# Reordering the prologue, the hand-over and the end of a masked attention layer

### Which function is being tuned?

```python
h = jnp.maximum(_layernorm(x, axis=-1), 0.0)      # no gain, no bias, eps 1e-5
q, k, v = h @ Wq.T, h @ Wk.T, h @ Wv.T
mask = adj.T
attn = jax.nn.softmax(jnp.where(mask, q @ k.T, -1e30), axis=1)
attn = jnp.where(mask, attn, 0.0)
out = x + attn @ v
```

### Which lines change?

- Wv is scaled on VectorE before the statistics of group 1, and ten small matmuls whose output nothing reads run while TensorE waits for A.
- The turn of group g+1 stands behind the scores of group g, not ahead of them; hT_lo of a group stands ahead of the reciprocal chain on VectorE. The table of Exp is loaded at group 4.
- GpSimd waits for the second rstd batch before it makes edge biases, and makes them in pairs between V's low halves.
- V's low halves of groups 4 to 7 are made by VectorE straight from PSUM, without the float32 copy by ScalarE. The two accumulators become one tensor of two banks, so a copy of a V group is one instruction of 1024 columns where it was two of 512.
- The low halves of tile 0 and of tile 31 are made by VectorE. For tile 31 the products of the low half of V go into the same columns as the others, and the step that scaled them apart is left out.

The diff, without the declared semaphores, the renamed `acc_ps[par]` and unchanged lines between the parts:

```diff
     EARLY = 2
+    LATE_V = XGROUPS // 2
     GT = 4
...
     BUSY_BEFORE_WEIGHTS = 10
+    BUSY_BEFORE_G = 10
     ACT_CHUNKS = 1
...
         score_ps = [ps(f"score_ps{i}", [P, 2 * BANK]) for i in range(2)]
-        acc_ps = [ps(f"acc_ps{i}", [P, BANK]) for i in range(2)]
+        acc_ps = ps("acc_ps", [P, 2 * BANK])
         g_ps = [ps(f"g_ps{i}", [P, BANK]) for i in range(KC)]
         xT_ps = g_ps
-        a_ps, wvT_ps, norm_ps = acc_ps[0], acc_ps[1], acc_ps[0]
+        a_ps, wvT_ps, norm_ps = acc_ps[:, 0:BANK], acc_ps[:, BANK:2 * BANK], acc_ps[:, 0:BANK]
         total_ps = score_ps[0]
...
 
+        def acc(par):
+            return acc_ps[:, par * BANK:(par + 1) * BANK]
+        def wait_lo(engine, i, g):
+            if is_tile(i, 0):
+                engine.wait_ge(first_lo_ready, g + 1)
+            elif is_last(i):
+                engine.wait_ge(last_lo_ready, g + 1)
+            elif exists(i):
+                engine.wait_ge(lo_ready, PIECES * (i - 1) + g + 1)
+        def biases_made(i, g):
+            pairs = isinstance(i, int) and i < 2 * EARLY
+            return EARLY * (i // EARLY * PIECES + g) + i % EARLY + 1 if pairs else PIECES * i + g + 1
         def piece(t, g):
...
                 wait_alone(sp, edges_loaded, 16 * i)
-                wait_alone(sp, bias_ready, PIECES * (i - 1))
+                if exists(i - 2):
+                    wait_alone(sp, bias_ready, biases_made(i - 2, PIECES - 1))
                 sp.dma_start(edges[par][:, :], rows(adjT, i)).then_inc(edges_loaded, 16)
...
             def turn_lo(i, par, g):
-                wait_alone(sp, lo_ready, PIECES * i + g + 1)
+                wait_lo(sp, i, g)
+                sp.nop(nofuse=True)
                 sp.dma_start_transpose(turned(par, 1, g), piece(p_lo, g)).then_inc(lo_turned[g], 16)
...
 
-            for i in range(EARLY):
-                for g in range(PIECES):
-                    bias_of(i, g)
-            for g in range(XGROUPS):
+            pool.wait_ge(rstd_ready, 2)
+            bias_of(0, 0)
+            bias_of(1, 0)
+            for g in range(LATE_V):
+                if g < PIECES - 1:
+                    bias_of(0, g + 1)
+                    bias_of(1, g + 1)
                 pool.wait_ge(v_read, g + 1)
...
                                    ).then_inc(v_ready, 1)
-                if g % 2 and g < XGROUPS - 1:
-                    bias_of(2, g // 2)
-                    bias_of(3, g // 2)
-            bias_of(2, PIECES - 1)
-            bias_of(3, PIECES - 1)
+            for g in range(PIECES):
+                bias_of(2, g)
+                bias_of(3, g)
 
             def stage(i, r, n):
-                if exists(i):
+                if exists(i) and not is_last(i):
                     for g in range(PIECES):
...
 
-            pool.wait_ge(v_ready, XGROUPS)
-            stage(0, 0, 0)
             stage(1, 1, 0)
...
                            scale=OPERAND_SCALE ** -2).then_inc(wv_norm_ready, 1)
-            batch_std(1)
-            normalise(1, 0, 1)
             def split_first_g_hi(n):
...
                 act.wait_ge(exp_ready, PIECES * i + g + 1)
-                wait_reuse(act, lo_ready, PIECES * (i - 1) + g + 1)
+                wait_lo(act, i - 1, g)
                 wait_reuse(act, hi_turned[g], 16 * i)
...
                 wait_reuse(act, attn_ready, i)
-                act.activation(low_part[:, :], acc_ps[par][:, D:2 * D], ACT.Copy,
+                act.activation(low_part[:, :], acc(par)[:, D:2 * D], ACT.Copy,
                                scale=inv_sums[:, par:par + 1]).then_inc(low_part_ready, 1)
...
                 act.wait_ge(v_ps_ready, g + 1)
-                wait_reuse(act, v_ready, g - 1)
-                for j in range(2):
-                    chunks = slice(g * XG + 2 * j, g * XG + 2 * j + 2)
-                    v_ps = acc_ps[j][:, :].rearrange("p (c d) -> p c d", d=D)
-                    act.activation(vv[:, chunks, 0:D], v_ps, ACT.Copy)
-                    last = act.activation(v_f[g % 2][:, 2 * j:2 * j + 2, :], v_ps, ACT.Copy)
-                last.then_inc(v_read, 1)
+                v_ps = acc_ps[:, :].rearrange("p (c d) -> p c d", d=D)
+                v_hi = vv[:, g * XG:(g + 1) * XG, 0:D]
+                if g < LATE_V:
+                    wait_reuse(act, v_ready, g - 1)
+                    act.activation(v_hi, v_ps, ACT.Copy)
+                    act.activation(v_f[g % 2], v_ps, ACT.Copy).then_inc(v_read, 1)
+                else:
+                    act.activation(v_hi, v_ps, ACT.Copy).then_inc(late_v_hi_ready, 1)
 
...
                 par = r % 2
-                if exists(i - 2):
+                if exists(i - 2) and not is_last(i - 2):
                     if not is_tile(i, EARLY):
...
             split_first_g_hi(0)
-            normalise(1, 1)
             act.wait_ge(wvT_ready, 1)
...
                            ACT.Copy).then_inc(wvT_hi_ready, 1)
-            group_hT_hi(1)
+            batch_std(1)
             split_first_g_hi(1)
-            batch_std(2)
-            normalise(2)
+            normalise(1)
             for g in range(XGROUPS):
-                if 0 < g < XGROUPS - 1:
+                if g < XGROUPS - 1:
                     group_hT_hi(g + 1)
+                if g == 0:
+                    batch_std(2)
                 if g in BATCH_AT:
                     batch_std(BATCH_AT[g])
-                if 0 < g < XGROUPS - 2:
+                if g == 4:
+                    act.preload_act_table(ACT.Exp)
+                if g < XGROUPS - 2:
                     normalise(g + 2)
                 if g == XGROUPS - 1:
-                    act.wait_ge(v_ready, XGROUPS - 1)
-                    act.wait_ge(neg_a_ready, 1)
-                    probabilities(0, 0, 0, 1)
+                    act.wait_ge(v_ready, LATE_V)
+                    probabilities(0, 0, 0, 2)
                 v_hi_of(g)
-            probabilities(0, 0, 1)
+            probabilities(0, 0, 2)
             probabilities(1, 1)
...
 
+            def split_late_v_lo(g):
+                dve.wait_ge(late_v_hi_ready, g - LATE_V + 1)
+                chunks = slice(g * XG, (g + 1) * XG)
+                dve.tensor_tensor(vv[:, chunks, D:2 * D], acc_ps[:, :].rearrange("p (c d) -> p c d", d=D),
+                                  vv[:, chunks, 0:D], ALU.subtract).then_inc(late_v_ready, 1)
             def split_first_g_lo(n):
...
 
-                dve.wait_ge(bias_ready, PIECES * i + g // 2 + 1)
+                dve.wait_ge(bias_ready, biases_made(i, g // 2))
                 dve.wait_ge(scores_ready, EARLY * g + i + 1)
...
 
-                dve.wait_ge(bias_ready, PIECES * i + j + 1)
-                dve.wait_ge(lo_ready, PIECES * (i - 2) + j + 1)
+                dve.wait_ge(bias_ready, biases_made(i, j))
+                wait_lo(dve, i - 2, j)
                 if j:
...
                 wait_reuse(dve, attn_scaled_ready, i)
-                dve.scalar_tensor_tensor(attn[:, :], acc_ps[par][:, 0:D], inv_sums[:, par:par + 1], low_part[:, :],
+                dve.scalar_tensor_tensor(attn[:, :], acc(par)[:, 0:D], inv_sums[:, par:par + 1], low_part[:, :],
                                          ALU.mult, ALU.add).then_inc(attn_ready, 1)
...
 
+            def split_p_lo(i, par, g, ready):
+                dve.wait_ge(hi_ready, PIECES * i + g + 1)
+                wait_reuse(dve, lo_turned[g], 16 * i)
+                dve.tensor_tensor(piece(p_lo, g), piece(score[par], g), piece(p_hi, g),
+                                  ALU.subtract).then_inc(ready, 1)
+            def finish_last(i, par):
+                dve.wait_ge(weighted, PIECES * (i + 1))
+                dve.wait_ge(inv_sums_ready, i + 1)
+                dve.wait_ge(y_ready, i)
+                dve.scalar_tensor_tensor(attn_scaled[:, :], acc(par)[:, 0:D], inv_sums[:, par:par + 1],
+                                         v_scale_row[:, :], ALU.mult, ALU.mult).then_inc(attn_scaled_ready, 1)
+                dve.wait_ge(attn_scaled_ready, i + 1)
+                dve.wait_ge(x_res_loaded, 16 * (i + 1))
+                dve.wait_ge(y_stored, 16 * i)
+                dve.tensor_tensor(y[:, :], attn_scaled[:, :], x_res[:, :], ALU.add).then_inc(y_ready, 1)
             def stage(i, r, n):
                 par = r % 2
+                if is_tile(i, TILES):
+                    for g in range(PIECES):
+                        split_p_lo(TILES - 1, 1 - par, g, last_lo_ready)
+                if is_tile(i, TILES + 1):
+                    finish_last(TILES - 1, par)
+                    return
                 if is_tile(i, EARLY):
+                    split_p_lo(0, 0, 0, first_lo_ready)
+                    split_p_lo(0, 0, 1, first_lo_ready)
+                    split_late_v_lo(XGROUPS - 1)
                     for j in range(PIECES):
                         mask(i, par, j)
+                        if j < 2:
+                            split_p_lo(0, 0, 2 + j, first_lo_ready)
                     bias_for_exp(i, par, PIECES - 1)
```

(50 more changed lines are left out.)

### Where does the old version spend its time?

How to read it: one execution, slowest core, us unless ns; L and a number is a source line. 1 busy time by engine, 2 the same in 40 slices (tenths; PEclk the granted TensorE clock), 3 DMA queues, 4 the chain that set the end, 5 groups by cost and what they waited for, 6 DMA issues and landing times.

```text
span 756.3 us, 12327 instructions
## 1 busy us (share of the span) xinstructions
PE 729.4 (96%) x3986; PEld 396.7 (52%) x3986; DVE 280.6 (37%) x639; ACT 478.0 (63%) x639; POOL 307.9 (41%) x164
## 2 busy tenths in 40 slices
PE   5888699999999999999999999999999999999997
PEld 4656355555555555555555555555555555555554
DVE  6875225223243333222343332233343333223332
ACT  3666982776665666766665667766665667756642
POOL 3235681444432344444332444443332444443332
PEclk8799899999999999999999999999999999999999
DMA  7400397857665677656655777556656776656555
GB/s 243 140 1 1 54 183 144 170 109 141 144 125 124 145 153 153 121 116 138 136 125 127 153 153 147 117 114 139 135 125 139 153 153 135 121 118 135 107 110 118
DMA packets 289224, 97.60 MB, mean 129 GB/s; under 512 B 272048, under 2 KB 285104, under 8 KB 289200
## 3 DMA queue, kind: packets, MB, share of 16 engines
q1 hardware_dynamic: 289200, 97.30, 60.3%
HBM read 25.95 MB, written 4.19 MB: 40 GB/s over the span
## 4 chain that ended last, share of the span: by engine, by line
PE 86%; issue 1%; DMA 0%; ACT 0%; DVE 0%; SPq 0%; DVEq 0%
PE score_ps L772 41%; PE acc_ps L804 28%; PE acc_ps L805 14%; PE g_ps L765 2%; DMA pT<-p_lo 0%; ACT score L444 0%; SPq L271 0%; ACT p_hi L451 0%; DVE attn L625 0%; ACT low_part L471 0%; DVE attn_scaled L629 0%; DVE y L634 0%; DVE exp_bias L606 0%; DVE score L581 0%; DVE row_max L581 0%
## 5 line engine op out<-in xcount | busy, mean ns | idle before, releaser
L341 POOL TENSOR_TENSOR p_lo<-score,p_hi 128x1024 f16<-128x1024 f32 x128 | 272.6, 2132 | 382.1 <-ACT p_hi L451 378.1
L804 PE MATMUL acc_ps<-vv,pT 128*128 128x512 f16 x1024 | 334.6, 379 | 1.1 <-DMA pT<-p_lo 1.1
L444 ACT ACTIVATE score<-score,exp_bias,a_norm 128x1024 f32<-128x1024 f32 x128 | 157.5, 1230 | 200.7 <-DVE exp_bias L606 199.5
L805 PE MATMUL acc_ps<-vv,pT 128*128 128x256 f16 x1024 | 279.1, 273 | 0.0
L804 PEld LDWEIGHTS acc_ps<-vv,pT 128*128 128x128 f16 x1024 | 100.2, 98 | 122.6 <-issue 2.1
L772 PE MATMUL score_ps<-hT_hi,gT_hi 128*128 128x512 f16 x512 | 153.6, 382 | 6.4 <-DVE row_max L581 6.4
L581 DVE CUSTOM_DVE_ANT_0 score<-score_ps,edge_bias 128x1024 f32<-128x1024 f32 (+1 forms) x32 | 38.0, 1190 | 322.5 <-PE score_ps L772 242.6
L772 PE MATMUL score_ps<-hT_lo,gT_hi 128*128 128x512 f16 x512 | 153.2, 381 | 0.0
L772 PE MATMUL score_ps<-hT_hi,gT_lo 128*128 128x512 f16 x512 | 153.2, 381 | 0.0
L581 DVE CUSTOM_DVE_ANT_0 score<-score_ps,edge_bias,row_max 128x1024 f32<-128x1024 f32 (+1 forms) x104 | 125.6, 1211 | 66.7 <-PE score_ps L772 47.4
L451 ACT ACTIVATE p_hi<-score 128x1024 f16<-128x1024 f32 x128 | 135.3, 1057 | 8.8 <-ACT score L444 4.1
(11 more groups left out here) (84 smaller groups left out, 307.5 us busy)
## 6 DMA issues: line engine op xcount, KB each, us to landing
edges<-in_adjT SPq DMA_DIRECT2D x32, 512.0 KB, 3.6
pT<-in_x SPq DMA_DIRECT2D x8, 512.0 KB, 7.4
x_res<-in_x SPq DMA_DIRECT2D x32, 128.0 KB, 2.3
out<-y SPq DMA_DIRECT2D x32, 128.0 KB, 2.4
pT<-p_hi SPq DMA_TRANSPOSE x128, 3.2
pT<-p_lo SPq DMA_TRANSPOSE x128, 3.3
p_hi<-in_Wq SPq DMA_DIRECT2D x1, 256.0 KB, 3.8
p_hi<-in_Wk SPq DMA_DIRECT2D x1, 256.0 KB, 4.7
```

Of the source, the lines that this page charges most:

```text
L341: pool.tensor_tensor(piece(p_lo, g), piece(score[par], g), piece(p_hi, g), ALU.subtract).then_inc(lo_ready, 1)
L444: act.activation(piece(score[par], g), piece(score[par], g), ACT.Exp, bias=exp_bias[:, par:par + 1], scale=a_norm[:, 0:1], accum_out=piece ...
L804: pe.matmul(acc_ps[par][:, :], pT[:, par, 0, c, :], vv[:, c, :], start=(c == 0), stop=False)
L805: last = pe.matmul(acc_ps[par][:, 0:D], pT[:, par, 1, c, :], vv[:, c, 0:D], start=False, stop=(c == CHUNKS - 1))
```

### What were the times without the change?

| what | before |
|---|---|
| time, median of 3 | 761.31 us (760.54 to 762.6) |
| the profiled execution's own time | 758.05 us |
| its span | 756.3 us |
| TensorE matmul (PE) busy | 729.4 us, 96% |
| ScalarE (ACT) busy | 478.0 us, 63% |
| GpSimd (POOL) busy | 307.9 us, 41% |
| VectorE (DVE) busy | 280.6 us, 37% |
| mean granted TensorE clock | 0.983 |
| end of the first g product (14.02 + 0.64), start of the first scores | 14.66 us, 27.26 us |
| last scores of group 7 end, scores of tile 2 start their third piece | 78.03 us, 92.40 us |
| a pair of score matmuls at full clock, and just behind a gap | 0.59 us, 1.06 us |
| turning a group at full clock (8 transposes) | 1.04 us |

### Faster or slower?

Faster: a run takes 0.79% less time than it did.

The changed kernel takes 752.32 us, median of 9 runs (750.52 to 756.4); the kernel before, run beside it, 759.74 us (755.52 to 762.6, 9 runs). The ratio is 0.9921, 95% interval 0.9896 to 0.9945: faster by 0.8%, some 6 us by the ratio and 7.4 us by the medians, where 15 were forecast and 738 to 752 us was the range. V(g) stands for the value products of group g (line 853 after, 789 before), a turn for the eight transposes of a group on TensorE (788, 727).

The account below looks back on a forecast made before the run. The prediction took TensorE, 96% busy, to bound the kernel and the change to act on its run's two ends. Terms: 10 - 3 + 6.5 + 1.5 = 15 us, so 761.3 - 15 = 746.3 us, range 738 to 752.

Parts of the forecast that it names:

- the start: Up to the first scores: Wv scaled at once and a later turn start them at 17 us, not 27.26; 10 us gained.
- the hand-over: Transition after the groups: TensorE's 6.4 us mask wait and half clock go, with VectorE making tile 0's low halves; 6.5 us gained.
- The groups: First scores to those of group 7: old waits and half clock go, new waits ahead of V come; 3 us lost.
- its own terms (6.4 + 2 + 1 - 3.8 - 2): Groups: stalls of 3.2 us twice, ScalarE 2, added turn 1, less old waits 3.8 and half clock about 2.
- The end: After the last tile: low_part step (0.48 us) and one VectorE step (0.49) go, last low half 0.9 sooner; 1.5 us gained.
- The other side: VectorE falls behind, every group stalls 3 us at half clock, the transition keeps its gap: 762 us; no separate chance given.

### Why was the prediction wrong?

The forecast was 746.3 us with a range of 738 to 752; measured were 752.3 us. **The main cause of the measured outcome:** the start and the hand-over gave 17.0 us, close to the 16.5 forecast, and the stretch of the eight groups between them (from the first scores to those of group 7) gave 12.8 us back (50.8 us before, 63.6 after), where the forecast counted 3. TensorE's new waits and the half clock behind them took it. With one VectorE instruction moved, V's late low half ahead of the next group's hT_lo, that stretch took 56.6 us and the kernel 746.6 instead of 752.3 us; with one square root on ScalarE moved behind the normalising of group 2, it took 59.7 us (1.3 us of the 3.9 saved may be the clock's chance) and the kernel 747.8.

- **The groups, the step that failed.** "I count 3 us lost" named the right waits ahead of the V products: two stalls of 3.2 us for VectorE, in groups 5 and 6 (3.4 and 3.1 measured), and 2 us for ScalarE in group 3 (1.4 measured there, and 1.4 more in group 1). With 1.3 us ahead of two turns (the transposes of a group on TensorE) they came to 10.6 us where 8.4 were counted. What the forecast left out was their price. Behind three of the four waits ahead of V TensorE's granted clock stood at 0.53 to 0.62, and V products that take 2.6 us took 4.1, 4.8 and 4.2: 5.2 us, half of the 10.6 us of waits again. Behind the fourth, in group 3, the clock held. Besides, the two turns that waited for ScalarE were paced by its normalising chunk by chunk and took 1.8 instead of 0.9 us each. The sum had credited the same effect where old waits went (2 us) and not charged it for the new ones; and its own terms (6.4 + 2 + 1 - 3.8 - 2) make 3.6 us, not 3. From 3.6 to 12.8 us the 2.2 us of longer waits, the 5.2 of half clock and the 1.8 of paced turns make the difference; smaller terms cancel. It also missed that ScalarE waits 3.5 us at group 0 for the statistics of group 3, which is the wait in group 1.
- **The start, right in size, too simple in its reason.** 10 us were forecast, 10.4 came. From the first g product to the first scores it is 11.1 us: the wait of 6.6 and the turn of 1.7, which the forecast named, and 2.7 us of products at half clock, which it did not name. Wv scaled at once does nothing alone: in the kernel before with that edit only, the time stayed (759.0 against 759.5 us), since TensorE then waited 6.3 us for the turn of group 1, whose rstd steps took 1 us each while GpSimd made biases. In the changed kernel GpSimd waits for that rstd, and the steps took 0.16 us; that this wait of GpSimd is what was missing follows from the step times and was not run alone. The turn's place moved the first scores but not the end: with the turn back ahead of them they came 3.2 us later, and the kernel took 751.0 us. The V products of group 1 started no later for it, 15.8 against 16.1 us after the first g product, as they wait for ScalarE. So not all of the 10.4 us was worth having. The ten idle matmuls, which the forecast left out, are worth 2.9 us ahead of the first scores: without them the kernel took 755.1 us (752.2 to 758.6, which overlaps the 750.5 to 756.4 of the changed kernel).
- **The hand-over, right in size, one of its two reasons wrong.** 6.5 us were forecast and 6.6 came: TensorE's wait for a mask fell from 6.4 to 1.3 us, and 1.5 us of half clock behind it went. The forecast had VectorE make tile 0's low halves faster, and start with each high half. The faster piece, VectorE's 1.2 us against GpSimd's 2.1, was not needed; the early start was what counted, and it needed no VectorE. With tile 0's low halves back on GpSimd the hand-over took 14.3 us, no longer than 14.5, and the kernel 752.5. GpSimd was late before because V's last low half and a pair of biases stood ahead. With the V half on VectorE and the biases made before the first high half was there, it started 3.5 instead of 10.5 us after the last scores. What of that is due to the biases and what to V's halves was not separated; in the kernel before the pair of biases took 2.05 of these 7.0 us, and the V half 2.13 behind 4.48 us in which GpSimd waited for ScalarE's copy.
- **The end, half a microsecond too large.** 1.5 us were forecast, 1.0 came: the one VectorE step and the ScalarE step. The last low half, 0.9 us sooner, bought nothing. From the last tile's first exponential to the end of the last turn issued on the DMA queue it was 14.37 us before (731.66 to 746.03) and 14.35 after (727.53 to 741.88): the issues stand back to back, at 1.25 to 1.29 us each between a first pair of 3.54 and a last pair of 2.66.
- **The other side** that the forecast named, VectorE falling behind in every group with the hand-over's gap kept, did not come. VectorE stalled TensorE in two groups by its order, not by its load: it was idle for 7.8 us ahead of one of the two.

### What carries over to other kernels?

Price a new wait of TensorE with the slow stretch behind it as well, and as a range: here 10.6 us of waits in the groups cost 5.2 us more at half clock, and the same wait of 1.4 us cost 1.5 us more in one execution and nothing in another. When an engine takes over a step that frees a buffer, put that step ahead of whatever in its queue waits for the engine that needs the buffer. And before a wait is removed, ask what the next instruction would wait for: here the wait of 6.6 us only moved to the next turn until other orders were changed with it.

### What did the runs show of the hardware?

- **VectorE behind GpSimd.** Steps of four columns took 0.16 us alone and 0.96 to 0.99 us while GpSimd made biases of 1.05 us each, but a RECIPROCAL in the same stretch took 0.18. In the changed kernel it still happens at group 4, where two steps took 0.98 and 0.99 us and ScalarE's normalising waited 2.6 us for the chain. A product of 128x256 with two inputs in SBUF took 2.18 us beside GpSimd's p_lo and 0.42 us without it. The Trainium skill, "GPSIMD Engine Reference", Specifications, says that GpSimd's SBUF interfaces are shared with VectorE, with contention for VectorE instructions "in a 2-port perf mode or with two SBUF inputs". The trace agrees for the steps with two inputs (0.96 and 2.18 us); that the one-input step of 0.99 us ran in such a mode no run here shows.
- **The clock after a short wait is not settled by that wait.** Behind the same two waits (0.5 us ahead of the turn of group 2, 1.38 us ahead of the V products of group 1) these products took 4.1 us in the changed kernel, 4.3 with V's late low half moved ahead on VectorE and without the ten idle matmuls, and 2.6 with tile 0's low halves on GpSimd. The Trainium skill, "TensorE: Matmul & The Clock Gate", What's actually happening, has two clocks for TensorE, 1.2 and 2.4 GHz, set by how busy it was recently. The two levels agree with the pairs of 0.63 and 0.38 us. So one execution moves by 1.5 us at such a place, which may be one part of the scatter of several us.
- **The weights' arrival moves the start.** The first g product began at 12.6 to 12.8 us in six profiles, at 13.33 in that of the changed kernel, where the first product of the weights waited 1.8 us for Wk instead of 0.3, and at 15.52 in that with V's late low half moved ahead, where it waited 2.6 us. So the way to the first scores is compared from that product.
